# Norm scale and bias moved from the weights to transposed z, and the setup spread over the first stage

**Profile.** One profiled execution on the slowest core, in us unless ns is written; L12 is line 12 of the kernel. 1 busy time (PEld: TensorE's weight loads), 2 busy tenths in 40 slices (PEclk: granted clock), 3 DMA queues, 4 the chain that ended last, 5 costly groups with the idle time before them and its releaser, 6 DMA issues. The chain is left out here.

```text
span 479.0 us, 7481 instructions
## 1 busy us (share of the span) xinstructions
PE 456.3 (95%) x2334; PEld 373.8 (78%) x2334; DVE 340.0 (71%) x604; ACT 216.6 (45%) x423; POOL 277.0 (58%) x320
## 2 busy tenths in 40 slices
PE   4988999999999997999999999999999999899997
PEld 3766788878776776888878878888788888788885
DVE  5779888886799945655665888888778762665553
ACT  4863222222677734555542222222165651655553
POOL 2467544442799611977783344444368980487782
PEclk9998999999999999999999999999999999999999
DMA  7701111000222410333342111110100000033332
GB/s 246 282 24 44 47 44 44 27 18 1 88 89 66 155 44 1 109 134 131 133 140 81 44 45 44 45 45 23 44 1 0 1 1 1 23 134 130 133 133 110
DMA packets 19400, 34.81 MB, mean 73 GB/s; under 512 B 2572, under 2 KB 2600, under 8 KB 19368
## 3 DMA queue, kind: packets, MB, share of 16 engines
q1 hardware_dynamic: 19352, 34.38, 21.5%
q10 hardware_dynamic: 16, 0.00, 0.0%
HBM read 25.99 MB, written 8.39 MB: 72 GB/s over the span
## 5 line engine op out<-in xcount | busy, mean ns | idle before, releaser
L647 ACT ACTIVATE z<-PS,filmB,filmA 128x128 f32<-128x128 f32 x128 | 48.7, 456 | 49.7 <-PE PS L1088 49.7
L365 POOL TENSOR_TENSOR exp_q<-exp_q,rq 128x512 f32<-128x512 f32 x26 | 27.4, 1052 | 67.7 <-DVE rq L732 67.7
L404 POOL TENSOR_TENSOR z_low<-z,z_high 128x512 fp32r<-128x512 f32 x32 | 45.7, 1433 | 27.4 <-ACT z_high L566 27.4
L1082 PE MATMUL PS<-Wo_high,ek_high 128*128 128x512 f32 x128 | 53.3, 417 | 1.6 <-DVE ek_low L1008 1.4
L504 ACT ACTIVATE exp_q<-eq 128x512 f32<-128x512 f32 (+1 forms) x32 | 20.2, 632 | 72.2 <-PE PS L1088 53.0
L1082 PE MATMUL PS<-Wk_high,zT_high 128*128 128x512 f32 x120 | 50.9, 424 | 0.1
L1082 PE MATMUL PS<-ek_high,z_high 128*128 128x512 f32 x128 | 50.8, 397 | 0.0
L1084 PE MATMUL PS<-Wo_high,ek_low 128*128 128x512 f32 x128 | 50.4, 393 | 0.0
L1083 PE MATMUL PS<-Wo_low,ek_high 128*128 128x512 f32 x128 | 50.1, 391 | 0.0
L1084 PE MATMUL PS<-ek_high,z_low 128*128 128x512 f32 x128 | 49.9, 390 | 0.0
L1083 PE MATMUL PS<-ek_low,z_high 128*128 128x512 f32 x128 | 49.9, 390 | 0.0
(11 more groups left out here) (149 smaller groups left out, 1055.3 us busy)
## 6 DMA issues: line engine op xcount, KB each, us to landing
xs<-in_x SPq DMA_DIRECT2D x62, 256.0 KB, 2.5
out<-z SPq DMA_DIRECT2D x32, 256.0 KB, 2.0
z<-in_L_cond_film_emb_W SPq DMA_DIRECT2D x16, 256.0 KB, 2.5
k<-in_L_cond_Wk SPq DMA_DIRECT2D x4, 256.0 KB, 4.3
k<-in_L_cond_Wq SPq DMA_DIRECT2D x4, 256.0 KB, 7.5
eq<-in_L_cond_Wv SPq DMA_DIRECT2D x1, 1024.0 KB, 8.8
eq<-in_L_cond_film_out_W SPq DMA_DIRECT2D x1, 1024.0 KB, 9.0
z<-in_x SPq DMA_DIRECT2D x2, 256.0 KB, 2.7
```

Of the source, the lines that this page charges most:

```text
L365: g.tensor_tensor(heads(es[:, :]), heads(es[:, :]), per_head(rq[:, u, :]), ALU.mult).then_inc(en_ready, 1)
L404: g.tensor_tensor(z_l[:, i % RING, :], z32[:, i, :], z_h[:, i % RING, :].bitcast(F32), ALU.subtract).then_inc(zl_ready, 1)
L647: a.activation(s32[:, u, cols], PS[:, T_BANK[u], cols], ACT.Silu, bias=filmB[:, c, b:b + 1], scale=filmA[:, c, b:b + 1]).then_inc(silu_rea ...
L1082: nc.tensor.matmul(out_ps, lh, rh, start=start, stop=False)
```

**Timings so far.**

- time, median of 3 runs: 481.0 us (480.8 to 482.67)
- the profiled execution: 480.91 us, span 479.0 us
- TensorE busy: 456.3 us (95%)
- VectorE busy: 340.0 us (71%)
- ScalarE busy: 216.6 us (45%)
- GpSimd busy: 277.0 us (58%)

**Reference program.**

```python
xn = _layernorm(x, norm_scale, norm_bias)          # x: (2, 2048, 512) float32
q = xn @ Wq + bq                                   # 512 x 512 each, 16 heads of 32
k = where(src_mask == 1, -inf, xn @ Wk + bk)
v = where(src_mask == 1, 0.0, xn @ Wv + bv)
q, k = softmax(q, over the head's 32 columns), softmax(k, over the 2048 rows)
y = q @ (k^T v)                                    # per head
h = _layernorm(y, ...) * (1 + scale) + shift       # scale, shift = silu(emb) @ film_emb_W + film_emb_b
out = x + silu(h) @ film_out_W + film_out_b
```

**Modification.**

- The weights k, q and o are split as they come from memory. The high parts of Wq are made on GpSimd. Nothing is added to bk and bq any more, and the two bias-row matmuls are gone.
- ScalarE applies the norm scale and bias to each transposed z, in place in PSUM, one activation for each of the four 128-column blocks, before the high part is copied out.
- For v, scale and bias stay as they were; the products with nb, the scaled Wv, the high and low parts of Wo and the same-head vector are spread over tiles 2 to 11 of batch 0. The split of emb goes from VectorE to GpSimd.
- In batch 0 the running maximum of k starts at tile 6, with up to two tiles a step afterwards.
- Twenty matmuls of ident by ident, whose result isn't used, are put around the first transposes.
- The mask and bias loads move behind the weights; emb is loaded on ScalarE's queue.

```diff
+            def norm_affine(tile, u):
+                act.wait_ge(t_done, tile + 1)
                 for c in range(C):
+                    cols = PS[:, 4 + u, c * P:(c + 1) * P]
+                    a.activation(cols, cols, ACT.Identity, bias=nb_c[:, c:c + 1],
+                                 scale=ns_c[:, c:c + 1]).then_inc(xnT_ready, 1)
...
                 def zT_high(i, u):
-                    act.wait_ge(t_done, n0 + i + 1)
+                    norm_affine(n0 + i, u)
+                    act.wait_ge(xnT_ready, C * (n0 + i + 1))
...
+            def wq_high_part(c):
+                pool.wait_ge(w_in["q"][c], 16)
+                g.tensor_copy(Wh["q"][:, c, :], w_raw["q"][:, c, :]).then_inc(wq_high, 1)
...
+            def wk_high_part(c):
+                act.wait_ge(w_in["k"][c], 16)
+                a.activation(Wh["k"][:, c, :], w_raw["k"][:, c, :], ACT.Copy).then_inc(wk_high, 1)
...
                 if b == 0:
-                    zT_high(0, 0)
-                    high_parts("k")
-                    zT_high(1, 1)
-                    high_parts("q")
-                    nb_times("k")
-                    nb_times("q")
-                    zT_high(2, 0)
-                    nb_times("v")
+                    wk_high_part(0)
+                    wk_high_part(1)
+                    act.wait_ge(vec_ready, 1)
+                    zT_high(0, 0)
+                    wk_high_part(2)
+                    wk_high_part(3)
+                    zT_high(1, 1)
+                    zT_high(2, 0)
...
             stats(0, 0, 0)
+            dve.wait_ge(vecT, 1)
+            v.tensor_copy(vec_c[:, 0:2 * C], PS[:, 7, 0:2 * C]).then_inc(vec_ready, 1)
             normalize(0, 0, 0)
             stats(0, 1, 1)
-            dve.wait_ge(vecT, 1)
-            v.tensor_copy(vec_c[:, 0:2 * C], PS[:, 7, 0:2 * C]).then_inc(vec_ready, 1)
+            wk_low_part(0)
             normalize(0, 1, 1)
-            dve.wait_ge(vec_ready, 1)
+            wk_low_part(1)
             zT_low(0, 0, 0)
-            low_parts("k", 0)
+            wk_low_part(2)
+            wk_low_part(3)
+            for c in range(C):
+                wq_low_part(c)
             zT_low(0, 1, 1)
-            low_parts("q", 1)
...
+                    for i in range(2, TILES - 4):
+                        stats(b, i + 2, i % 2)
+                        zT_low(b, i + 1, 1 - i % 2)
+                        k_keep(b, i, i % 2)
+                        q_sum_heads(b, i - 1, 1 - i % 2)
+                        normalize(b, i + 2, i % 2)
+                        q_sum_invert(b, i - 1, 1 - i % 2)
...
+                        q_out(i, i % 2)
+                        if i == KMAX_FROM:
+                            k_max_first_two()
+                        for tile in k_max_tiles(i):
+                            k_max(b, tile)
...
+            def warm(n):
+                for _ in range(n):
+                    nc.tensor.matmul(PS[:, 1, 0:P], ident[:, :], ident[:, :], start=True, stop=True)
...
             pe.wait_ge(ident_s, 2)
+            warm(5)
             pe.wait_ge(vec01_in, 32)
             nc.tensor.transpose(PS[:, 7, 0:2 * C], vec_rows, ident[0:2 * C, 0:2 * C]).then_inc(vecT, 1)
+            warm(6)
             transpose_z(0, 0, 0)
...
                 if b == 0:
+                    warm(4)
                     transpose_z(0, 1, 1)
+                    warm(5)
                     for c in range(C):
-                        pe.wait_ge(w_low, c + 1)
                         if c == 0:
                             pe.wait_ge(zTl_ready, 1)
+                        pe.wait_ge(wk_low, c + 1)
                         last = three(PS[:, 0, :], zT_h[:, 0, c, :], zT_l[:, 0, c, :], Wh["k"][:, c, :],
                                      Wl["k"][:, c, :], c == 0, c == C - 1)
                     last.then_inc(k_done, 1)
                     project_q(0, 0)
-                    pe.wait_ge(consts, 1)
                     project_k(1, 1)
-                    bias_rows(0, "k", 6)
                     transpose_z(0, 2, 0)
                     project_q(1, 1)
-                    bias_rows(1, "q", 7)
```

More of the change, by code:

```diff
@@ L115, in cond_block @@
         w_raw = {"k": k32[:, 8:12, :], "q": k32[:, 12:16, :], "v": eq[:, 8:12, :], "o": eq[:, 12:16, :]}
-        bkq_b = {"k": z32[:, 8, :], "q": z32[:, 9, :]}
-        nbW = {"k": z32[:, 4:8, :], "q": eq[:, 4:8, :], "v": k32[:, 4:8, :]}
+        nbW_v = [z32[:, tile, :] for tile in (15, 14, 10, 11)]
         vec_rows = z32[0:2 * C, 12, 0:P]
@@ L141, in cond_block @@
         consts, pow_s, ident_s, head_s = sem("consts"), sem("pow_s"), sem("ident_s"), sem("head_s")
-        w_high, w_low = sem("w_high"), sem("w_low")
+        wk_high, wk_low, wq_high, wq_low, wo_high = (
+            sem(n) for n in ("wk_high", "wk_low", "wq_high", "wq_low", "wo_high"))
         vec01_in, qsum_s, en_ready = sem("vec01_in"), sem("qsum_s"), sem("softmax_q")
-        vecT, vec_ready, nbW_s, nbsum_s, cps_done, ckq_s, cv_s = (
-            sem(n) for n in ("vecT", "vec_ready", "nb_times_w", "nb_sum", "c_ps_done", "ckq_s", "cv_s"))
+        vecT, vec_ready, nbW_s, nbsum_s, cv_s = (sem(n) for n in ("vecT", "vec_ready", "nb_times_w", "nb_sum", "cv_s"))
         next_in = [sem("next_x_in_0"), sem("next_x_in_1")]
@@ L150, in cond_block @@
             sem(n) for n in ("mv_ready", "ve_s", "rstd_ready", "z_ready", "te_kept"))
-        t_done, zTh_ready, zTl_ready = sem("t_done"), sem("zTh_ready"), sem("zTl_ready")
+        t_done, xnT_ready, zTh_ready, zTl_ready = sem("t_done"), sem("xnT_ready"), sem("zTh_ready"), sem("zTl_ready")
         k_done, k_evac, kmax_s, q_done, q_evac, qmax_s, qsub_s, eq_ready = (
@@ L203, in cond_block, with k_max_tiles @@
         LOADS = TILES - 1
+        KMAX_FROM = 6
+        def k_max_tiles(i):
+            if i < KMAX_FROM:
+                return []
+            last = 2 + 2 * (i - KMAX_FROM)
+            return [2] if i == KMAX_FROM else [tile for tile in (last - 1, last) if tile <= TILES - 5]
         def zT_at(i, u):
@@ L242, in _ @@
             load_w("k", wk)
-            sp.dma_start(bkq_b["k"], bk.partition_broadcast(P)).then_inc(bkq_in, 16)
-            sp.dma_start(mask_i[:, :, :], mask.rearrange("b (p i) -> p b i", i=TILES)).then_inc(mask_in, 16)
             load_w("q", wq)
-            sp.dma_start(bkq_b["q"], bq.partition_broadcast(P)).then_inc(bkq_in, 16)
             for b in range(B):
@@ L254, in _ @@
                 if b == 0:
-                    for i in range(2, 4):
-                        load_p1(i, i % 2)
+                    load_p1(2, 0)
+                    sp.dma_start(mask_i[:, :, :], mask.rearrange("b (p i) -> p b i", i=TILES)).then_inc(mask_in, 16)
+                    sp.dma_start(ck_b[:, :], bk.partition_broadcast(P)).then_inc(bkq_in, 16)
+                    load_p1(3, 1)
+                    sp.dma_start(cq_b[:, :], bq.partition_broadcast(P)).then_inc(bkq_in, 16)
                     load_w("v", wv)
@@ L261, in _ @@
                                      vec.rearrange("(c p) -> c p", p=P)).then_inc(vec_in, 16)
-                    sp.dma_start(emb_s[:, :, :], emb.rearrange("b (p c) -> p b c", c=EC)).then_inc(emb_in, 16)
                     load_w("o", wo)
@@ L333, in _, with wo_low_part @@
                             base=DH - 1, pattern=[[DH, HB], [0, DH]], channel_multiplier=-1).then_inc(head_s, 1)
[L336 to L346, removed]
+            def wo_low_part(c):
+                pool.wait_ge(wo_high, c + 1)
+                g.tensor_tensor(Wl["o"][:, c, :], w_raw["o"][:, c, :], Wh["o"][:, c, :].bitcast(F32),
+                                ALU.subtract).then_inc(wo_low, 1)
@@ new lines, in wq_high_part, with nb_sum, split_emb @@
+            def wq_high_part(c):
+                pool.wait_ge(w_in["q"][c], 16)
+                g.tensor_copy(Wh["q"][:, c, :], w_raw["q"][:, c, :]).then_inc(wq_high, 1)
+            def nb_sum(c):
+                pool.wait_ge(nbW_s, c + 1)
+                pool.wait_ge(nbsum_s, c - 1)
+                g.tensor_tensor(nbW_v[0], nbW_v[0], nbW_v[c], ALU.add).then_inc(nbsum_s, 1)
+            def split_emb():
+                pool.wait_ge(emb_ready, B)
+                g.memset(emb_wide[:, :, :, :], 0.0).then_inc(emb_s1, 1)
+                g.tensor_copy(emb_hl[:, :, 0, :], emb_g[:, :, :]).then_inc(emb_s1, 1)
+                pool.wait_ge(emb_s1, 2)
+                g.tensor_tensor(emb_hl[:, :, 1, :], emb_g[:, :, :], emb_hl[:, :, 0, :].bitcast(F32),
+                                ALU.subtract).then_inc(emb_s1, 1)
+                g.tensor_copy(emb_hl[:, :, 2, :], emb_g[:, :, :]).then_inc(emb_s1, 1)
+                g.tensor_copy(emb_hl[:, :, 3, :], emb_wide[:, :, 0, :]).then_inc(emb_s1, 1)
@@ L348, in _, with cv_masked @@
+            def cv_masked():
+                pool.wait_ge(cv_s, 2)
+                g.tensor_tensor(cvm[:, :, :],
+                                same_head[:, :, :].rearrange("p h d -> p (h d)").unsqueeze(1).broadcast_to([P, C, P]),
```

(222 more changed lines are left out.)

**Predicted.** TensorE was taken as the bound. Gaps 3, bias rows 1.5 and clock 1.5 gained, less 1.5 for ScalarE's operations, gave 4.5, about 5 with the warm start: 476.0 us, range 471.5 to 480.5.

**Effect.** New time over old: 0.9981, so close to no change.

| | before | after |
|---|---|---|
| time, median of 20 runs | 481.38 us (480.8 to 482.67) | 480.63 us (479.46 to 481.92) |
| ratio to before, 95% interval | | 0.9981 (0.9973 to 0.9989) |
| the profiled execution: time, span | 480.91, 479.0 us | 479.68, 478.0 us |
| TensorE busy | 456.3 us | 458.5 us |
| ScalarE busy | 216.6 us | 256.2 us |

The kernel is 0.2% faster, a gain of 0.75 us where about 5 was forecast. The windows of after that answer to the earlier trace rows show that the gain does come in the first 54 us: of the three gaps one is left, 1.96 us, and the granted clock stays at 1.00.

The account below looks back on a forecast made before the run.

Parts of the forecast that it names:

- What bounds the kernel: Whole kernel: TensorE bounds it, busy without a gap inside the first stage from 54 us on.
- The gain in the crowded first tiles: Before 54 us: about 3 of 3.9 us of gaps back, plus 1.5 for bias rows and 1.5 for the clock.
- The two bias-row matmuls: Taken off TensorE before 54 us: 1.02 us, with a wait or two some 1.5 us gained.
- Most of the clock, about 1.5 us, comes back: Last gap stretch before 54 us: granted clock of 0.86, worth about 1.5 us, mostly regained.
- The start gives about nothing, or half a microsecond: First q projection ends about where it did; the warm start may lift the total gain from 4.5 to about 5.
- The step that failed: Setup crowding VectorE before 54 us moves to ScalarE, GpSimd or later tiles; the sum charges nothing for the later tiles.
- The price of the four ScalarE operations, 1.5 us: 1.83 us a tile fits into 1.95 us of waiting; 0.7 at each batch's first-stage end, 1.5 in all.
- The rival, z late on every tile by the four operations, 9.6 us in all: VectorE meets z late on all 32 tiles, 0.3 us each, against 5 gained: about 486 us; slower given 0.08.

**Why the prediction was wrong.**

The main cause of the small result: the changed kernel wins 6.9 us in the first six tiles and hands 5.7 of it back, 2.45 of that in tiles 9 to 14 of batch 0, where two maxima of k a step make VectorE, not TensorE, the limit. With one maximum a step as the tiles come, and nothing else changed, the five steps shrink from 34.50 to 32.31 us and the kernel takes 479.21 us beside 481.72 for the kernel before. A second cause is the granted clock: half of the changed kernel's executions have a mean of 0.995 or 0.996, and their median is 481.41 us instead of the others' 479.75.

- **What bounds the kernel.** The prediction took TensorE as the limit from 54 us on. That held for the kernel before, but for a wait of 0.42 us at 106.8 us. In the changed one VectorE has a stretch of its own: a round of 6.83 us without a wait, against TensorE's 6.41.
- **The gain in the crowded first tiles.** Gaps, clock and bias rows were to give about 6 us. The lead at tile 6 is 6.86 us in an execution that kept its clock, though of the 3.9 us of gaps one of 1.96 is left, where about 0.9 was expected to be. Of that lead 1.20 us was no gain but a delay: nine small operations of TensorE for the v bias moved from a gap to a step that has none (7.61 us instead of 6.41).
- **The two bias-row matmuls.** The 1.02 us read for both is that of one: the kernel's single matmul shows as two records, and the second bias row stands at 23.58 us with another 1.02. By the starts (19.52 us, and 20.38 for the operation behind it) one holds TensorE for 0.86 us, so the 1.5 us put down for the two, waits included, came near by luck.
- **Most of the clock, about 1.5 us, comes back.** In the profiled execution it does: the granted clock is 1.00 from 42 to 54 us, where it was 0.86. But ten of twenty executions have a mean granted clock of 0.995 or 0.996 and take 481.11 to 481.92 us, the other ten 479.46 to 480.16, so about half of this term is missing from the median. What the fall costs the kernel before isn't shown: in a second series three of its twenty executions have a mean clock of 1.000 and take 482.48 to 482.60 us, longer than fifteen with 0.996 (481.04 to 481.77).
- **The start gives about nothing, or half a microsecond.** About right: the last matmul of the first q projection starts at 15.97 us, before at 16.57. It rests on the warming matmuls: without them, in executions at full clock (a mean of 0.999 or more), the kernel takes 481.3 instead of 479.75 us, since its first k projection then runs at one matmul every 0.43 us instead of 0.23.
- **The step that failed: the setup could be moved "to later tiles" at no price.** The sum had no term for it. VectorE was busy 10.0 to 10.4 of every 12 us there before, so one more operation of 0.68 us a step would just have fitted. But two maxima of k come back in one step, and the pair takes 2.14 us, not twice 0.68, so VectorE's round grows past TensorE's step. The price is 2.45 us, and 1.20 for the nine operations, where the sum had nothing.
- **The price of the four ScalarE operations, 1.5 us.** The mechanism was right, and the four are shorter in a row than reckoned, 1.48 us instead of 1.83: in the middle of batch 1 z's high part is ready 0.13 us before it is wanted and the step stays at 6.41 us. Each end of a first stage costs about 0.47 us against 0.7 allowed. The passage between the batches, where TensorE comes to wait 0.16 and 0.44 us for z's low part, was left out of the sum and costs 1.14 us. With the four left out (q and k without norm scale and bias) the kernel takes 479.37 us, 2.2 under the changed one by the ratios.
- **The rival, z late on every tile by the four operations, 9.6 us in all.** It didn't happen: in the five long steps ScalarE's work falls from 17.54 to 10.15 us with the four operations left out, and the steps keep their length (34.51 us).

The account closes: 6.86 less 1.20, 2.45, 0.47, 1.14 and 0.47 is 1.13 us, and the spans of the two profiled executions differ by 1.0. That is an execution that kept its clock; the ten that did not bring the median gain down to 0.75 us.

**What to carry to other kernels.**

Work that is moved out of a crowded stretch has to be priced where it lands: add it to that stretch's own round on each engine and compare with the round of the engine that leads. Deferred work that comes back two at a time can cost more than twice one, so spread it one a step. After such a change, follow one periodic event through both traces: where its lead over the old kernel shrinks, the price is paid.

**What the runs showed of the hardware.**

**Two maxima in a row beside GpSimd's shift of q took more than twice one.** In the trace of the changed kernel one maximum takes 0.68 us (at 94.26 us), a pair 2.14 (at 80.58 us). GpSimd's shift of q starts between the starts of the two and takes 1.43 us instead of 1.05. The timeline of GpSimd in that step:

```profile
79.42 1.05 POOL L391 TENSOR_TENSOR exp_q<-exp_q,rq 128x512 f32<-128x512 f32 x1 [0.52 <-DVE rq L786]
80.74 1.43 POOL L386 TENSOR_TENSOR eq<-eq,q_max 128x512 f32<-128x512 f32 x1 [0.27 <-DVE q_max L778]
```

The likely order is that the first maximum holds up the shift, and the shift the second maximum: 0.68 us for the first leaves 1.46 for the second. At 59.63 us, where a second maximum has a row of its own, it takes 1.35 us, with a shift from 59.01 us on. In the run with one maximum a step the shift still takes 1.43 us, at 81.71, but the maximum ahead of it only 0.68. The Trainium skill, page "SBUF — State Buffer", section "SBUF: two separate sides", states that VectorE and GpSimd share a port pair as an exclusive lock, held for a whole instruction by whichever starts first; among VectorE's operations this is so for one with two SBUF inputs, as the maximum is, against a GpSimd operation that reads SBUF. The traces agree with it in the times above (0.68 and 1.46 us, 1.43 instead of 1.05). No run here took GpSimd's shift away to show it alone.

**The clock after a short wait.** In the run with one maximum a step TensorE waits 2.2 us for z near 38 us, and then the granted clock is 0.52, the level of 1.2 GHz, for most of the next 3 us. Its windows (busy us and count of TensorE, its weight loads, VectorE, ScalarE and GpSimd, then the granted clock, DMA share, GB/s), and then those of the changed kernel, where a wait of 1.96 us at the same place left the clock at 1.00:

```profile
36.00:39.00 3.00, 0.77 (x5) 0.62 (x4) 3.00 (x7) 1.72 (x3) 1.19 (x3) 0.92 0.01 3
39.00:42.00 3.00, 3.00 (x10) 2.43 (x9) 2.49 (x6) 2.08 (x5) 2.61 (x4) 0.52 0.33 87
```

```profile
36.00:39.00 3.00, 1.04 (x8) 0.93 (x8) 2.48 (x6) 2.05 (x4) 0.83 (x1) 1.00 0.00 0
39.00:42.00 3.00, 3.00 (x17) 2.49 (x16) 2.38 (x5) 1.82 (x6) 2.64 (x5) 1.00 0.29 87
```

The step from tile 5 to tile 6 takes 8.05 us in the first (38.38 to 46.43) and 6.47 in the second (37.98 to 44.45): one such fall cost 1.6 us. By their mean granted clocks the same kernel has it in some executions and not in others. With the twenty warming matmuls left out the wait is 1.96 us as well, and in the profiled execution the clock was 0.53 from 40 to 43 us; so the length of the wait alone doesn't decide. What does is left open. The profiled execution with one maximum a step has a second fall later, a granted clock of 0.73 from 182 to 188 us. The Trainium skill, page "TensorE: Matmul & The Clock Gate", section "Part 1: The HAM clock gate (the "warmup" mystery)", states that the array's clock runs at half rate when the engine has been idle and at full rate when it has been busy. The slow first projection without the warming matmuls agrees, at 0.43 us a matmul against 0.23, though the profile's clock column reads 1.00 there.
